# Attention of heads of eight on one core: 32-row tiles against zero-padded keys on all rows

**Profiler page.** How to read it: one execution, slowest core, us unless ns; L and a number is a source line. 1 busy time by engine, 2 the same in 40 slices (tenths; PEclk the granted TensorE clock), 3 DMA queues, 4 the chain that set the end, 5 groups by cost and what they waited for, 6 DMA issues and landing times.

```text
span 1163.5 us, 14010 instructions
## 1 busy us (share of the span) xinstructions
PE 993.0 (85%) x5356; PEld 583.3 (50%) x5356; DVE 671.9 (58%) x1220; ACT 465.9 (40%) x670; POOL 375.9 (32%) x281
## 2 busy tenths in 40 slices
PE   5999989697777679999999987778999999998777
PEld 3445444344443344555545467645455544556764
DVE  5644554554546436666755647644766675555763
ACT  2333334434455134444444433313444444543341
POOL 3122111000001015555544542301555554354320
PEclk9567566758688789999999988988999999998899
DMA  5000000000200020000000004000000000000000
GB/s 204 1 1 1 1 1 1 1 1 1 72 28 1 1 64 1 1 1 1 1 1 1 1 1 136 1 0 1 1 1 1 1 1 1 1 1 1 1 1 18
DMA packets 11229, 15.99 MB, mean 14 GB/s; under 512 B 827, under 2 KB 9116, under 8 KB 11036
## 3 DMA queue, kind: packets, MB, share of 16 engines
q1 hardware_dynamic: 11164, 15.11, 4.0%
HBM read 14.58 MB, written 0.52 MB: 13 GB/s over the span
## 4 chain that ended last, share of the span: by engine, by line
PE 68%; DVE 22%; ACT 6%; issue 4%; DMA 0%; POOL 0%; DVEq 0%; ACTq 0%
PE st L914 10%; PE oacc L930 10%; PE work L871 5%; PE oacc L1152 4%; PE work L888 4%; PE oacc L1163 3%; DVE mneg L1586 3%; PE work L878 3%; PE oacc L951 3%; DVE mneg L1531 2%; PE work L1174 2%; PE oacc L1021 2%; PE work L1057 2%; PE work L1184 2%; PE work L1129 1%
## 5 line engine op out<-in xcount | busy, mean ns | idle before, releaser
L1586 DVE TENSOR_REDUCE mneg<-work 128x2 f32<-128x1024 f32 x128 | 156.0, 1222 | 99.3 <-PE work L888 99.1
L795 POOL TENSOR_TENSOR psum<-psum,probs 128x1024 f32<-128x1024 f32 x64 | 151.1, 2361 | 67.4 <-ACT probs L1277 64.4
L1277 ACT ACTIVATE probs<-st 128x1024 f32<-128x1024 f32 x128 | 131.0, 1023 | 104.3 <-PE st L914 104.3
L795 POOL TENSOR_TENSOR psum<-probs 128x1024 f32<-128x1024 f32 x32 | 76.1, 2377 | 200.2 <-ACT probs L1277 200.2
L930 PE MATMUL oacc<-probs,v 128*64 128x512 f32 x512 | 139.7, 624 | 0.0
L806 POOL TENSOR_TENSOR x_res<-x_res,rows 128x512 f32<-128x512 f32 x20 | 25.8, 1288 | 206.8 <-DVE z L1432 202.6
L1327 ACT ACTIVATE probs<-work 77x1024 f32<-77x1024 f32 (+4 forms) x67 | 53.3, 809 | 89.9 <-PE work L1129 83.6
L1531 DVE TENSOR_REDUCE mneg<-work 128x8 f32<-128x616 f32 (+4 forms) x59 | 47.7, 817 | 65.7 <-PE work L1106 43.6
L1582 DVE TENSOR_TENSOR lo<-work,hi 128x1024 fp32r<-128x1024 f32 x32 | 39.2, 1224 | 79.2 <-ACT hi L1338 79.0
L888 PE MATMUL work<-hi 64*128 64x512 f32 x256 | 65.0, 505 | 5.8 <-DVE lo L1582 4.1
L767 POOL TENSOR_SCALAR_AFFINE_SELECT probs<-probs 128x256 f32<-128x256 f32 x64 | 26.0, 409 | 132.1 <-ACT probs L1327 132.1
(11 more groups left out here) (223 smaller groups left out, 2018.0 us busy)
## 6 DMA issues: line engine op xcount, KB each, us to landing
wa<-wts_in SPq DMA_DIRECT2D x2, 832.0 KB, 6.3
wb<-wts_in SPq DMA_DIRECT2D x1, 1344.0 KB, 11.3
rows<-rows_in SPq DMA_DIRECT2D x1, 896.0 KB, 6.7
w_l3m<-wts_in SPq DMA_DIRECT2D x1, 768.0 KB, 12.6
w_l2m<-wts_in SPq DMA_DIRECT2D x1, 768.0 KB, 4.2
x_res<-x_in SPq DMA_DIRECT2D x2, 256.0 KB, 4.0
w_l2m<-wts_in SPq DMA_DIRECT2D x1, 512.0 KB, 8.6
wa<-l2saq SPq DMA_DIRECT2D x1, 512.0 KB, 3.5
```

What stands on the lines that cost most here:

```text
L795: pool.tensor_tensor(total, one, probs2[:, u], ALU.add).then_inc(pair_added, 1)
L1277: act.activation(probs2[:, u], st[:, :, :], ACT.Exp, scale=HB ** -0.5).then_inc(st2_taken, 1)
L1586: dve.tensor_reduce(mneg[:, u, 0:HB + 1:HB], w[:, :, :], AX.X, ALU.max, negate=True).then_inc(work_free[it.slot], 1)
```

**Starting point.**

- time, median of 3 runs: 1168.38 us (1162.9 to 1170.74)
- the profiled execution, its own time: 1165.25 us
- span of its profile: 1163.5 us
- mean granted clock of TensorE: 0.866 of full speed
- PE busy: 993.0 us (85%)
- DVE busy: 671.9 us (58%)
- ACT busy: 465.9 us (40%)
- POOL busy: 375.9 us (32%)
- chain that ended last: PE 68%, DVE 22%, ACT 6%, issue 4%

**Task.**

```python
# block 0: B, T, C = 2, 512, 128; H, HD = 16, 8; enc is 2 x 77 x 96
h = layernorm(x)
q, k, v = heads(h @ qkv_w + qkv_b)
attn = einsum('bhtd,bhsd->bhts', q, k) * scale
attn = where(causal, -inf, attn); attn = where(tgt_mask, -inf, attn)
x = x + (softmax(attn) @ v) @ proj_w + proj_b
h = layernorm(x)
q = heads(h @ q_w + q_b); k, v = heads(enc @ k_w + k_b), heads(enc @ v_w + v_b)
x = x + (softmax(q @ k.T * scale, masked) @ v) @ out_w + out_b
h = layernorm(x); x = x + gelu(h @ mlp1_w + mlp1_b) @ mlp2_w + mlp2_b
# block 1: cross attention of the same shape, then its MLP
# blocks 2 and 3: self attention, cross attention (16 heads of 64), gated MLP
```

**Patch.** Keys of four heads, each with its 32 rows, are no longer used from a 32-row tile of the array. They are copied into a buffer that is zero in all rows but the head's own: four DMAs of 32 rows a step move them from k4 to kp4 (three buffers; the cross keys go to ks4, which ScalarE filled before). A maximum or score matmul then contracts over all 128 rows of the quad's queries, and the zeros drop the other heads. For the maxima, several heads lie side by side in the moving operand: tile 0 takes four heads in one matmul, tile 1 two heads, tiles 2 and 3 one head; the causal mask is added to all heads of such a matmul at once, 9 times a step in place of 16. An item of a short tile holds four heads where it held two, so a step has 6 maxima items and 6 score items in place of 8 and 8, and ScalarE's exp and VectorE's reduction follow that. GpSimd zeroes kp4 at the start. The value products keep their 32-column tiles. The split of step g+2 moves up, to between the value products of tile 1 and the last gap. Left out of the diff: semaphores, the list's opening, the cut and the reduction with their new shapes.

```diff
@@ -217,37 +217,37 @@
 
         first, last = g in QUAD_FIRST, g + 1 in QUAD_FIRST
         ahead = not last and g + 2 not in QUAD_FIRST
-        ms = ((0, 1), (2, 3), (4, 5), (6, 7)) if g + 1 < QSTEPS else ((), (0,), (1,), ())
+        ms = range(6) if g + 1 < QSTEPS else (0, None, 1, None, None, None)
 
         def extra(place):
             for job in beside.get(place, ()):
                 put(*job)
 
-        def gap(k, between=None):
-            m = ms[k]
-            most(g + 1, *m[:1])
-            score(g, 2 * k)
-            if between is not None:
-                between()
-            most(g + 1, *m[1:])
-            score(g, 2 * k + 1)
+        def gap(k):
+            if ms[k] is not None:
+                most(g + 1, ms[k])
+            score(g, k)
 
         gap(0)
+        gap(1)
         if not first:
             weigh(g - 1, QT - 1)
             divide(g - 1)
         extra("start")
-        gap(1)
+        gap(2)
+        if ahead:
+            query(g + 2)
+        gap(3)
         weigh(g, 0)
         if not first:
             project(g - 1)
         extra("mid")
-        gap(2, (lambda: query(g + 2)) if ahead else None)
+        gap(4)
         weigh(g, 1)
-        gap(3)
-        weigh(g, 2)
         if ahead:
             split(g + 2)
+        gap(5)
+        weigh(g, 2)
         turn(g + 1)
         extra("end")
 
...
@@ -486,10 +486,41 @@
     return sec * QSTEPS + s
 
 
+
+SELF_UNITS = ((0, (0, 1)), (0, (2, 3)), (1, (0, 1)), (1, (2, 3)), (2, (0, 1, 2, 3)), (3, (0, 1, 2, 3)))
+MOST_UNITS = ((0, (0, 1, 2, 3)), (1, (0, 1, 2, 3)), (2, (0, 1)), (2, (2, 3)), (3, (0, 1)), (3, (2, 3)))
+
+
+def keys_no(sec, s):
+
+    return s if sec == 0 else QSTEPS + (sec - 1) * QUADS + min(s, QUADS - 1)
+
+
 def unit_no(sec, s, u):
 
     g = quad_no(sec, s)
-    return 8 * g + u if sec == 0 else 8 * QSTEPS + 2 * (g - QSTEPS) + u
+    return 6 * g + u if sec == 0 else 6 * QSTEPS + 2 * (g - QSTEPS) + u
+
+
+def unit_of(n):
+
+    if n >= 6 * QSTEPS:
+        g, u = divmod(n - 6 * QSTEPS, 2)
+        return divmod(QSTEPS + g, QSTEPS) + (u,)
+    g, u = divmod(n, 6)
+    return 0, g, u
+
+
+def score_unit(sec, u):
+
+    return SELF_UNITS[u] if sec == 0 else (0, (2 * u, 2 * u + 1))
+
+
+def head_place(heads, j, width):
+
+    if len(heads) == 2:
+        return j % 2, 0
+    return j // 2, j % 2 * width
 
 
 def chunk_parts(c):
...
-        qk4 = at("qk4", [P, 3, 2, T], F32R)
+        q4 = at("q4", [P, 3, T], F32R)
+        k4 = at("k4", [P, 2, T], F32R)
+        vc4 = at("vc4", [P, 2, B, H * VW + VW])
+        place[0] = early_top
+        kp4 = at("kp4", [P, 3, 4, T], F32R)
+        kp4_top = place[0]
+        assert place[0] <= kp4_top
+        place[0] = kp4_top
-        vc4 = at("vc4", [P, 2, B, H * VW + VW])
...
@@ -706,7 +745,28 @@
                 at_ = WTS[LATE[i] + "1"]
                 sp.dma_start(w_late[LAYERS[i]][:], wts_in[:, at_:at_ + 3 * F]).then_inc(late_loaded[i], 16)
 
+            def spread_keys(sec, s):
+
+                i = keys_no(sec, s)
+                sp.wait_ge(k_split, i + 1)
+                if i == 0:
+                    sp.wait_ge(blank, 3)
+                if i == QSTEPS:
+                    sp.wait_ge(zeroed, ZEROED)
+                width = T if sec == 0 else B * SP_
+                home = kp4[:, s % 3] if sec == 0 else ks4[:, s]
+                for j in range(4):
+                    r = slice(j * ROWS, (j + 1) * ROWS)
+                    sp.dma_start(home[r, j, 0:width].bitcast(F32),
+                                 k4[r, i % 2, 0:width].bitcast(F32)).then_inc(keys_spread, 16)
+
+            for s in range(QSTEPS):
+                spread_keys(0, s)
+            for s in range(QUADS):
+                spread_keys(1, s)
             load_late(1)
+            for s in range(QUADS):
+                spread_keys(2, s)
             load_self(2)
             load_late(0)
             load_cross(2)
...
@@ -737,6 +797,8 @@
             for j in range(4):
                 pool.memset(mask_sel[0:1, ROWS * j + ROW_MASK:ROWS * j + ROW_MASK + 1], 1.0).then_inc(made, 1)
             pool.memset(mneg4[:], 0.0).then_inc(made, 1)
+            for i in range(3):
+                pool.memset(kp4[:, i].bitcast(F32), 0.0).then_inc(blank, 1)
             pool.memset(ks4[:].bitcast(F32), 0.0).then_inc(zeroed, 1)
             pool.memset(vc4[:], 0.0).then_inc(zeroed, 1)
             pool.wait_ge(zeroed, 2)
...
@@ -1083,32 +1149,32 @@
 
             def largest_quad(it, sec, s, u):
                 b, n = divmod(s, QUADS)
-                q4 = qk4[:, quad_no(sec, s) % 3]
+                q = q4[:, quad_no(sec, s) % 3]
                 if u == 0:
                     pe.wait_ge(split_done, quad_no(sec, s) + 1)
-                    if sec:
-                        pe.wait_ge(keys_spread, (sec - 1) * QUADS + min(s, QUADS - 1) + 1)
+                    pe.wait_ge(keys_spread, 64 * (keys_no(sec, s) + 1))
                 w = open_item(it)
                 if sec:
                     for i in range(2):
                         t = 2 * u + i
-                        mm = pe.matmul(w[:, i, 0:4 * SP_], q4[:, 0, t * P:(t + 1) * P], ks4[:, n, :, b * SP_:(b + 1) * SP_],
+                        mm = pe.matmul(w[:, i, 0:4 * SP_], q[:, t * P:(t + 1) * P], ks4[:, n, :, b * SP_:(b + 1) * SP_],
                                        start=True, stop=True)
-                else:
-                    t, hp = divmod(u, 2)
-                    keys = (t + 1) * P
-                    for h in range(2):
-                        j = 2 * hp + h
-                        r = slice(j * ROWS, (j + 1) * ROWS)
-                        pe.matmul(w[:, h, 0:keys], q4[r, 0, t * P:keys], q4[r, 1, 0:keys], start=True, stop=False,
-                                  skip_group_check=True, tile_position=(j * ROWS, 0))
-                    for h in range(2):
-                        mm = pe.matmul(w[:, h, t * P:keys], ident_r[:], after_q[:], start=False, stop=True,
-                                       skip_group_check=True)
+                    mm.then_inc(work_full, 1)
+                    return
+                t, heads = MOST_UNITS[u]
+                keys = (t + 1) * P
+                each = (4, 2, 1, 1)[t]
+                for i, j in enumerate(heads[::each]):
+                    pe.matmul(w[:, i, 0:each * keys], q[:, t * P:keys], kp4[:, s % 3, j:j + each, 0:keys], start=True, stop=False,
+                              skip_group_check=True)
+                for i in range(len(heads) // each):
+                    mm = pe.matmul(w[:, i, 0:each * keys].rearrange("p (h k) -> p h k", h=each)[..., t * P:keys], ident_r[:],
+                                   after_q[:].unsqueeze(1).to_broadcast([P, each, P]), start=False, stop=True,
+                                   skip_group_check=True)
                 mm.then_inc(work_full, 1)
 
             def turn_quad(it, sec, s):
-                for u in range(8 if sec == 0 else 2)[-3:]:
+                for u in range(6 if sec == 0 else 2)[-3:]:
                     taken(deep.item("AM", sec, s, u))
                 w = open_item(it)
                 for t in range(QT):
...
@@ -1117,17 +1183,18 @@
 
             def score_quad(it, sec, s, u):
                 b, n = divmod(s, QUADS)
-                q4 = qk4[:, quad_no(sec, s) % 3]
+                q = q4[:, quad_no(sec, s) % 3]
                 if u == 0:
                     taken(deep.item("AT", sec, s))
                 w = open_item(it)
-                kt, hp = divmod(u, 2) if sec == 0 else (0, u)
-                for h in range(2):
-                    j = 2 * hp + h
-                    r = slice(j * ROWS, (j + 1) * ROWS)
-                    left = q4[r, 1, kt * P:(kt + 1) * P] if sec == 0 else ks4[r, n, j, b * SP_:b * SP_ + S]
-                    mm = pe.matmul(w[0:left.shape[1], h, kt * P:T], left, q4[r, 0, kt * P:T], start=True, stop=True,
-                                   skip_group_check=True, tile_position=(j * ROWS, 0))
+                kt, heads = score_unit(sec, u)
+                width = T - kt * P
+                for j in heads:
+                    bank, c = head_place(heads, j, width)
+                    c += kt * P if len(heads) == 2 else 0
+                    left = kp4[:, s % 3, j, kt * P:(kt + 1) * P] if sec == 0 else ks4[:, n, j, b * SP_:b * SP_ + S]
+                    mm = pe.matmul(w[0:left.shape[1], bank, c:c + width], left, q[:, kt * P:T], start=True, stop=True,
+                                   skip_group_check=True)
                 mm.then_inc(work_full, 1)
 
             def weigh_quad(sec, s, kt):
...
@@ -1141,17 +1208,23 @@
                         taken(deep.item("AV", 2, 0))
                     else:
                         pe.wait_ge(v_kept, deep.count("AV", sec, b if sec == 0 else 0))
-                for hp in range(2):
-                    taken(deep.item("AX", sec, s, 2 * kt + hp))
+                units = [u for u in range(6 if sec == 0 else 2) if score_unit(sec, u)[0] == kt]
```

(81 more changed lines are left out.)

**Effect.** Change in run time: -3.5%.

The changed kernel takes 1126.48 us (median of 4 runs, 1121.74 to 1130.47) against 1166.87 us before (4 runs, 1162.90 to 1170.74): a ratio of 0.9652, with a 95% interval of 0.9601 to 0.9704. It is faster by 40.4 us. The profiled execution took 1126.92 us, its span is 1125.1 us, and the mean granted clock rose from 0.866 to 0.924.

The account below looks back on a forecast made before the run. TensorE was taken to set the pace, mostly at half clock. Self-attention steps were to gain 40 us and cross attentions about 8, so 1168 - 48 = 1120 us, with a range of 1085 to 1155.

Parts of the forecast that it names:

- The clock is low with 32-row tiles and high on the whole array: Self attention: clock 0.50 with 32-row maxima and scores, 1.00 with 128-row projections; using all rows would keep it high.
- 1.00 while the projections use all rows, 0.50 while maxima and scores run on 32 rows: Within a step of the first attention: granted clock 2.4 GHz or 1.2 GHz by kind of matmul, repeating after 24 us.
- A step from 24 to 19 us: Self-attention step: 24 x 0.68 = 16.3, plus 2.1, less 0.5 gives 18, taken as 19; 5 us x 8 = 40 us gained.
- the doubled columns: Self-attention step: 40 pair-blocks of scores and maxima no longer run two heads together, adding 2.1 us at 2.4 GHz.
- the masks: Self-attention step: 7 of 16 masks removed but their columns stay, saving 0.5 us at high clock, 1 us at low.
- ScalarE and VectorE have two instructions fewer a step, off the path: Self-attention step: both engines lose two instructions, off the path, so no time was counted for it.
- DMA latency mostly covered: Key copies, moved from ScalarE to DMA: latency mostly covered by the work between split and first use.
- The cross attentions: Cross steps: 32 pairs x 0.43 us paid, cancelled by a clock that is sometimes higher; about 8 us gained there.
- The way to the other side: Clock falls anyway as the engine pauses for VectorE and DMA: 26 and 14 us added, 1208 us; slower by over 1%: 0.07.

**Why the prediction was right in its result, and where its sum was wrong.**

It forecast 1120 us (1085 to 1155) and faster by over 1% with a chance of 0.86; the kernel took 1126.5 us. The main cause of the 40.4 us was the clock: with whole-array matmuls for scores and maxima TensorE ran at a mean of 0.91 of full speed in the self attention where it had run at 0.66. The prediction named it. But alone it is worth about half of the outcome, 20.8 us; the grouping of heads into fewer items and masks, which the prediction priced at 0.5 us a step, is the other half.

**The clock is low with 32-row tiles and high on the whole array: right in the mean.** Between the first and last division of the self attention the granted clock went from 0.66 to 0.91, and the time from 154.1 to 120.3 us. When the long score and maxima matmuls alone were put back on 32-row tiles, with everything else left as changed, the clock fell to 0.73, these steps took 140.5 us, and the kernel 1145.6 us; in that kernel PE was busy 100% of a 10 us stretch at 0.50. When whole-array matmuls were used without the grouping, the clock was 0.90 and the kernel took 1145.7 us, 20.8 us below the kernel before.

**"1.00 while the projections use all rows, 0.50 while maxima and scores run on 32 rows": not what the trace shows inside a step.** The clock doesn't switch with the kind of matmul. In the kernel before it was 1.00 from 87 to 93 us, with 32-row maxima and scores among the work; PE then paused for 1.0 us, and the clock stayed at 0.50 from 94 to 110 us, an output projection on all rows included. Read in windows of 0.25 us over the same self steps:

| kernel | falls of the clock | time at half clock | length of the low stretch behind each fall, us |
|---|---|---|---|
| before | 7 | 104.5 of 154.1 us | 13.5, 17.0, 20.5, 17.0, 13.8, 10.2, 3.5 |
| changed | 5 | 21.8 of 120.3 us | 3.2, 3.5, 3.5, 7.0, 3.2 |
| changed, long matmuls on 32-row tiles | 6 | 75.0 of 140.5 us | 17.0, 10.2, 10.2, 13.5, 13.8, 10.2 |
| whole array without the grouping | 4 | 27.3 of 139.0 us | 3.5, 13.5, 6.8, 3.5 |

What is missing to the time at half clock is the end of a stretch that began earlier. Just before every one of these falls PE had stood idle for 0.7 to 2.1 us in all; but many pauses were not followed by a fall, 14 of 17 of half a microsecond or more in the last kernel of the table. So what the whole-array matmuls changed in these profiles is mostly how long the clock stays down after it has fallen. One stretch of 13.5 us with whole-array matmuls and PE 97% busy shows that the tiles aren't all of it; what else decides is open. The Trainium skill, TensorE: Matmul & The Clock Gate, section "What's actually happening", says that "the default state is throttled, and activity releases the throttle". The trace agrees in part: every return to 1.00 in these steps came while PE was at work, but the kernel before also read 1.00 from 6 to 10 us, when PE had not run a matmul.

**A step from 24 to 19 us: nearly right in the difference, with terms that were off both ways.** Measured were 22.0 and 17.2 us, 4.8 us where 5 were forecast. The prediction added 2.1 us of full-clock time a step for the doubled columns and took off 0.5 for the masks. Length times clock gives an estimate of the measured terms: 154.1 x 0.66 / 7 = 14.5 us before, 139.0 x 0.90 / 7 = 17.9 us with whole-array matmuls alone, 120.3 x 0.91 / 7 = 15.6 us as changed. So whole-array matmuls cost about 3.4 us a step and not 2.1, since PE's idle time grew with them, from 16.0 to 24.9 us in the seven steps, and the grouping gave back about 2.2 us and not 0.5. One more profile of the changed kernel's own self steps gives 116.8 x 0.96 / 7 = 16.0 us, so these figures are good to some 0.4 us. That the two errors nearly cancel is luck.

**"ScalarE and VectorE have two instructions fewer a step, off the path": this is the step that failed.** Once the clock is high, scores wait for the PSUM slot that a maximum still holds. PE waited for VectorE's reductions for 7.5 us in the seven steps of the kernel before, 17.4 us with whole-array matmuls and still eight score items and eight maxima items a step, and 8.6 us with six and six. The grouping as a whole was worth 19 us (1145.7 to 1126.5 us), of which the masks, the only part that the sum counted, make 5.6 us by the medians, with overlapping intervals (1132.1 us with 16 masks and the items grouped).

**"DMA latency mostly covered": right in the steady steps, wrong at the start.** PE waited 3.0 us in all for the self attention's keys between 60 and 190 us, but 4.2 and 3.7 us for the first two sets, where no earlier step stands between split and first use.

**The start was missing from the sum.** Zeroing the key buffers held up VectorE's layer norm: an instruction of four elements a partition took 6.49 us in place of 1.15, and the first division came 6.6 us later than before. With the zeroing moved behind VectorE's masks it came at 58.8 us in place of 64.0. This term is about as large as what the sum had too much for the self steps, 40 us where 33.8 were gained between the first and last division. The sum also gave nothing to layers 2 and 3, whose code is unchanged and which were 3.4 us shorter in this profile; why is not known.

**The cross attentions: right in size.** 8 us were forecast and 7.2 measured, at a clock of 0.83 in place of 0.74; with their scores back on 32-row tiles that stage took 175.8 us in place of 170.7, at 0.79.

**The way to the other side** was that the clock falls all the same when PE pauses for VectorE and DMA, 1208 us. It does fall: 5 times in the seven steps, and PE is idle more than before, 14% against 10% of them. But it came back within 3 to 7 us each time, so the mean was 0.91.

**What to carry to other kernels.**

Where a profile shows TensorE busy but at half clock, look at whether its matmuls use a part of the rows: here zero-padding that doubled the time of the columns paid, since masks, projections and value products beside them got the clock too. When the bottleneck engine gets faster, price again what had been off the path: here the waits for VectorE's reductions grew from 7.5 to 17.4 us with whole-array matmuls alone, and the regrouping, which brought them back to 8.6 us, was worth as much as the clock. Put the set-up work of a new buffer where VectorE is idle, not only before its first use, and count the first step by itself, since no earlier step hides its latencies.

**What the runs showed of the hardware.**

The stall at the start was not expected. VectorE's TENSOR_SCALAR of four elements a partition lasted 6.49 us beside GpSimd's memsets, while the batch-norm instructions just before it and the 128x4 tensor-tensor steps after it (0.16 us each) kept their times; with the key buffers' memsets moved away it took 1.16 us. Even that was mostly the same wait: it ended with another memset, at 6.3 us, and a TENSOR_SCALAR on as many elements two instructions later took 0.17 us. The Trainium skill, SBUF — State Buffer, section "SBUF: two separate sides", says that GpSimd and a VectorE instruction in a two-port mode exclude each other through a shared pair of ports, and the one that comes second is blocked. The trace agrees with such a block, though no view shows the mode of the instruction; here the wait lasted until a row of five memsets was done, to 11.6 us, and not only the one under way.

The clock that the same code is granted differs from execution to execution: the same self steps had 0.91 and 120.3 us in one kernel's profile, with 5 falls of the clock, and 0.96 and 116.8 us in another's, with 2.
